# Adjacency tiles fetched by GpSimd, mask loads placed later, expert weights begun by ScalarE between two Gelus

**Profiler page.** The page is one execution under the profiler, slowest core; times in us unless marked ns, Lnnn a source line. Parts: engine busy times, 40 slices in busy tenths (PEclk is TensorE's granted clock), DMA queues, the critical chain, the costliest instruction groups (busy, mean ns, idle before and its releaser), DMA issues.

```text
span 3776.8 us, 46514 instructions
## 1 busy us (share of the span) xinstructions
PE 2216.8 (59%) x14209; PEld 1329.2 (35%) x14209; DVE 1752.7 (46%) x5158; ACT 1199.4 (32%) x2272; POOL 1108.2 (29%) x1197
## 2 busy tenths in 40 slices
PE   0014313676646855676656855576646866795687
PEld 0013211443424432443424432443425433543044
DVE  4223225543664446443664446452665346514713
ACT  1003101344313631344312631235312542363044
POOL 3534532334122422335122422425131521010000
PEclk9977655888868976788868976788868887898588
DMA  3527625732545325723445315724455316402200
GB/s 94 57 48 157 97 37 133 154 74 36 107 115 127 51 33 115 168 73 44 91 125 132 52 31 111 164 82 46 61 138 147 56 25 143 131 11 40 61 1 6
DMA packets 190540, 318.62 MB, mean 84 GB/s; under 512 B 28831, under 2 KB 115100, under 8 KB 190236
## 3 DMA queue, kind: packets, MB, share of 16 engines
q1 hardware_dynamic: 156700, 246.35, 24.2%
q0 software_dynamic: 33536, 68.75, 16.0%
HBM read 271.67 MB, written 42.93 MB: 83 GB/s over the span
## 4 chain that ended last, share of the span: by engine, by line
issue 29%; DVE 29%; PE 21%; DMA 12%; DVEq 5%; ACT 2%; SPq 2%; ACTq 0%; POOL 0%; POOLq 0%
DVE parts L1188 10%; DMA wbuf<-in_L_ffn_W 5%; DMA parts_dram<-parts 3%; PE PY L1554 3%; PE PA L1539 3%; DMA xn<-in_x 3%; PE PA L1542 3%; PE PH L1489 2%; DVE G L919 2%; DVEq L840 2%; DVE score L887 2%; DVE top L891 2%; PE PY L1501 2%; ACT HB L1335 1%; DVE xn L869 1%
## 5 line engine op out<-in xcount | busy, mean ns | idle before, releaser
L786 POOL DMA_INDIRECT G<-table,slot_idx x792 | 822.2, 1038 | 347.6 <-issue 347.6
L1188 DVE CUSTOM_DVE_ANT_0 parts<-PA,mask 128x1024 bf16<-128x1024 f32 x512 | 626.3, 1223 | 403.2 <-issue 403.2
L1335 ACT ACTIVATE HB<-PA 128x1024 f32<-128x1024 f32 x512 | 497.3, 1021 | 489.4 <-PE PA L1542 489.0
L624 POOL TENSOR_TENSOR pool_pad<-pool_pad 1x1 f32<-1x1 f32 x128 | 28.7, 224 | 1759.1 <-DVE expert L1027 549.8
L1516 PE MATMUL PA<-KS,QS 96*128 96x512 bf16 x1024 | 405.4, 492 | 227.8 <-DVE MX L1188 175.1
L1489 PE MATMUL PH<-rows_cols,wbuf 128*128 128x128 f32 x1472 | 261.4, 334 | 381.4 <-DMA wbuf<-in_L_ffn_W 316.5
L1539 PE MATMUL PA<-QS,KS 99*128 99x512 bf16 x1024 | 406.0, 397 | 41.8 <-DMA QS<-mT 36.1
L1318 ACT ACTIVATE HB<-PH,wbuf 128x128 f32<-128x128 f32 x736 | 210.5, 370 | 636.9 <-PE PH L1489 636.9
L1542 PE MATMUL PA<-identb,mask 128*128 128x128 bf16 x4096 | 407.9, 223 | 0.0
L1489 PEld LDWEIGHTS PH<-rows_cols,wbuf 128*128 128x128 f32 x1472 | 231.8, 238 | 439.1 <-DMA wbuf<-in_L_ffn_W 223.3
L1542 PEld LDWEIGHTS PA<-identb,mask 128*128 128x128 bf16 x4096 | 326.4, 100 | 131.5 <-issue 15.2
(11 more groups left out here) (196 smaller groups left out, 2689.1 us busy)
## 6 DMA issues: line engine op xcount, KB each, us to landing
wbuf<-in_L_ffn_W SPq DMA_DIRECT2D x184, 514.0 KB, 5.2
adj_sb<-in_adj SPq DMA_DIRECT2D x64, 512.0 KB, 4.5
adjm<-in_adj SPq DMA_DIRECT2D x64, 512.0 KB
G<-table,slot_idx POOLq DMA_INDIRECT x792
parts_dram<-parts SPq DMA_DIRECT2D x16, 768.0 KB, 7.3
QS<-parts_dram SPq DMA_DIRECT2D x48, 256.0 KB, 8.7
KS<-parts_dram SPq DMA_DIRECT2D x48, 256.0 KB, 8.9
rows_cols<-sorted_x SPq DMA_DIRECT2D x40, 256.0 KB, 5.5
```

The lines of the kernel that those rows point to most:

```text
L786: pool.indirect_dma_start(G[:, t % 2, s, :], None, table, bass.IndirectOffsetOnAxis(slot_idx[:, t, s:s + 1], axis=0), bounds_check=ROWS - ...
L1188: ins = dve.tensor_tensor_reduce(out=junk, in0=psum(ps, step)[:, :], in1=mask[:, t, :], scale=1.0, scalar=LOWEST, op0=ALU.add, op1=ALU.max ...
L1335: act.activation(HB[:, kc % 2, 2 * pr:2 * pr + 2, :], psum(ps, key)[:, :].rearrange("p (h q) -> p h q", h=2), ACT.Exp, scale=float(D) ** - ...
```

**Timings so far.**

| what | before |
|---|---|
| median of three runs | 3773.03 us (3769.39 to 3782.56) |
| profiled execution | 3778.5 us, span 3776.8 us |
| PE (TensorE matmul) busy | 2216.8 us, 59% |
| DVE (VectorE) busy | 1752.7 us, 46% |
| ACT (ScalarE) busy | 1199.4 us, 32% |
| POOL (GpSimd) busy | 1108.2 us, 29% |
| chain that ended last | issue 29%, DVE 29%, PE 21%, DMA 12% |
| hardware queue, software queue | 246.35 MB, 68.75 MB |
| SyncE's queue waiting for a find (L707) | 618.1 us, 32 times |
| SyncE's queue waiting for a mask step (L716) | 489.1 us, 55 times |
| SyncE's queue waiting for "dn" (L682) | 481.2 us, 103 times |
| PE up matmuls waiting for weights (L1489) | 316.5 us, 97 times |

**Computes.**

```python
x = x + _L0_gnn_ref(adj, _layernorm(x), W, b)       # first 25 neighbours: top_k, gather, max, linear, relu
x = x + _L0_ffn_ref(_layernorm(x), Wg, ...)         # 8 experts (128 -> 512 -> 128, exact gelu), the best 2 per node
x = x + _L1_gnn_ref(_layernorm(x), adj, Wq, ...)    # masked attention, 8 heads of 16
x = x + _L1_ffn_ref(_layernorm(x), router_w1, ...)  # 6 experts of three layers, the best 2 per node
```

**Modification.** Three things move. The adjacency tiles of a search (two and on) are issued by GpSimd, after it has seen the slot indices of find t and before it fetches the neighbours of t; a graph's first two tiles stay with SyncE and get semaphores of their own. The load of the next mask tile is placed after the first three score steps of a row tile instead of before all. The weight loads from block 3 on are issued by ScalarE: the list has the load for block j+1 right after "up" j, where the list before had it after "dn" j-2; no wait stands before it, since "up" j being full implies that "dn" j-2 is done.

```diff
             scores.append(("mask", t))
+            scores += [("s", t, h) for h in range(3)]
             if t + 1 < TILES:
                 scores.append(("load_mask", t + 1))
-            scores += [("s", t, h) for h in range(HEADS)]
+            scores += [("s", t, h) for h in range(3, HEADS)]
...
                 blocks.append(("up", j))
+                if j > 1 and j - 2 + WRING < BLOCKS:
+                    blocks.append(("wl", j - 2 + WRING))
             if j > 0:
                 blocks.append(("dn", j - 1))
-                if j - 1 + WRING < BLOCKS:
-                    blocks.append(("wl", j - 1 + WRING))
...
# SyncE
-                    elif kind == "wl":
+                    elif kind == "wl" and step[1] < WRING:
                         j = step[1]
-                        if j >= WRING:
-                            g, last = group_of(j - WRING)
-                            if last:
-                                sp.wait_ge(*is_full(ps, turn, ("y", g)))
-                            else:
-                                sp.wait_ge(*at(ps, turn, "dn", ("dn", j - WRING)))
-                        if j >= WRING:
-                            sp.sem_inc(s_slot, 1)
                         e = sp.value_load(expert[0:1, j:j + 1], min_val=0, max_val=E0 - 1)
-                        sp.dma_start(wbuf[:, j % WRING, :], wpack[e, :, :]).then_inc(S[f"wl{j % WRING}"], 16)
+                        sp.dma_start(wbuf[:, j, :], wpack[e, :, :]).then_inc(S[f"wl{j}"], 16)
...
-                    elif kind == "load_adj":
-                        t = step[1]
-                        sp.wait_ge(*at(ps, turn, "adjf", ("find", t - 2)))
-                        sp.dma_start(adj_sb[:, t % 2, :], adj_v[b + 2, t, :, :]).then_inc(S[f"adj{t % 2}"], 16)
...
# GpSimd, neighbours(ps, turn, b, t)
                 pool.wait_ge(*at(ps, turn, "idx", ("find", t)))
                 held_by(pool, pool_pad, True)
+                if t + 2 < TILES:
+                    pool.dma_start(adj_sb[:, t % 2, :], adj_v[b + 2, t + 2, :, :]).then_inc(S[f"adj{t % 2}"], 16)
...
# ScalarE, after the Gelus of "up"
+                    elif kind == "wl" and step[1] >= WRING:
+                        j = step[1]
+                        e = act.value_load(expert[0:1, j:j + 1], min_val=0, max_val=E0 - 1)
+                        act.dma_start(wbuf[:, j % WRING, :], wpack[e, :, :]).then_inc(S[f"wl{j % WRING}"], 16)
```

More of the change, by code:

```diff
@@ L270, in signals @@
         return [("tab", step, 16)]
-    if k in ("load_adj", "next_adj"):
+    if k == "load_adj":
         return [(f"adj{step[1] % 2}", step, 16)]
+    if k == "next_adj":
+        return [(f"adjn{step[1]}", step, 16)]
     if k in ("load_mask", "next_mask"):
@@ L527, in graph_kernel @@
         s_zero = sem("sorted_rows_zeroed")
-        s_slot = sem("weight_slot_given_up")
         s_bt = sem("bias_columns_copied")
@@ L533, in graph_kernel @@
             "took": "residual_taken", "resx": "residual_loaded", "tab": "table_stored",
-            "adj0": "adjacency_loaded0", "adj1": "adjacency_loaded1", "adjf": "adjacency_used",
+            "adj0": "adjacency_loaded0", "adj1": "adjacency_loaded1", "adjn0": "first_adjacency_loaded0", "adjn1": "first_adjacency_loaded1", "adjf": "adjacency_used",
             "adjm": "mask_adjacency_loaded", "adjmf": "mask_adjacency_used",
@@ L576, in at, with tile_in @@
             return S[name], reached(ps, turn, name, key)
+        def tile_in(ps, turn, t):
+            return at(ps, turn, f"adj{t % 2}", ("load_adj", t)) if t >= 2 else at(ps, turn, f"adjn{t}")
         def psum(ps, key):
@@ L711, in body @@
                             sp.wait_ge(*at(ps, turn, "adjf", ("find", TILES - 2 + t)))
-                        sp.dma_start(adj_sb[:, t, :], adj_v[b + 3, t, :, :]).then_inc(S[f"adj{t}"], 16)
+                        sp.dma_start(adj_sb[:, t, :], adj_v[b + 3, t, :, :]).then_inc(S[f"adjn{t}"], 16)
                     elif kind == "load_mask":
@@ L773, in _, with neighbours @@
             pool.wait_ge(S["out"], 16)
-            def neighbours(ps, turn, t):
+            def neighbours(ps, turn, b, t):
                 if t == 0:
@@ L812, in body @@
                     if kind == "find":
-                        neighbours(ps, turn, step[1])
+                        neighbours(ps, turn, b, step[1])
                     elif kind == "disp":
@@ L885, in find @@
                 which = dve.value_load(degree_class[0:1, t:t + 1], min_val=0, max_val=2)
-                dve.wait_ge(*at(ps, turn, f"adj{t % 2}", ("load_adj", t) if t >= 2 else None))
+                dve.wait_ge(*tile_in(ps, turn, t))
                 dve.scalar_tensor_tensor(out=score[:, :], in0=adj_sb[:, t % 2, :], scalar=0,
@@ L1256, in body @@
                         t = step[1]
-                        act.wait_ge(*at(ps, turn, f"adj{t % 2}", ("load_adj", t) if t >= 2 else None))
+                        act.wait_ge(*tile_in(ps, turn, t))
                         act.activation(edges[:, :], adj_sb[:, t % 2, :], ACT.Abs, accum_out=degree[:, :])
```

**Forecast.** The prediction took each graph's block stretch, with TensorE waiting for expert weights, as the bound: 35 us more per graph, 12 us back, net 23 in seven graphs; 3773 + 165 is about 3940 us, range 3830 to 4050.

**After the run.** New time over old: 1.0613, so slower.

The kernel takes 4006.62 us (median of 9 runs, 3995.18 to 4020.8) beside 3773.89 us (10 runs) of the kernel before: ratio 1.0613, 95% interval 1.0592 to 1.0634. It is 6.1% slower.

A forecast was written before the change was run, and what follows sets the result against it.

The forecast's parts named there:

- The main cause: Block stretch: from block 3 on, weight loads run one after another, each on the path, 35 us more per graph.
- The step of a block: Block stretch: one block's step takes 7.3 us with one load in flight, against 5.3 us before.
- a lone landing of 4.2: Weight loads: with one in flight, a landing estimated at 4.2 us, against a median of 5.2 before.
- The Gelu and the register load: ScalarE's part of a block step: Gelu 1.15 us, then register load and issue 0.8 us.
- "Up" to Gelu: Part of a block step: 1.16 us from the start of the up matmuls to the Gelu.
- What comes back: Block rows: SyncE freed of find and third mask saves 7.0 us of sorted rows, about 5 of first weights.
- The step that failed: Adjacency loads through GpSimd: claimed to come a few microseconds later but stay off the path.
- The first graph, unchanged: First graph's block stretch: paced by finds that share it, so left unchanged in the forecast.
- the sign: Whole kernel: slower, given a chance of 0.81; faster 0.14, within 0.3% 0.05.
- the main term: Block stretch: serial weight loads make it 152 us against 117, 35 us more per graph.
- The forecast's own sum: Whole kernel: net 23 us in each of seven graphs, written as 3773 + 165, about 3940 us.
- The way to the other side: Whole kernel faster, chance 0.14: landings 3.5 us, steps 6.6, 21 us lost, over 25 returned per graph, about 3735 us.

**Why the prediction was right in direction, and near in size partly by luck.**

**The main cause.** The kernel went from 3773.89 to 4006.62 us mainly because the weight loads, moved behind the Gelu of the block before, ran one at a time, as the prediction said. This alone made the kernel before 4.65% slower (3955.67 us); undoing it alone took the changed kernel from 4006.62 to 3724.32 us. It is the place and not the engine: with ScalarE still issuing, but as soon as the slot was free, the kernel took 3735.99 us; with ScalarE's issue left behind the Gelu and a fourth slot added, so that two loads could fly again, 3636.53 us. The Trainium skill, "Trainium Kernel Development and Optimization", section Key Constraints, says that DMAs from the queues of SyncE, ScalarE and GpSimd run on the same 16 engines and that issuing from several saves only the sequencer's issue time; the runs agree: at the same place in the order, ScalarE's issue gave a ratio of 0.9886 and SyncE's 0.9855.

**The step of a block.** The prediction put it at 7.3 us: Gelu 1.15, register load and issue 0.8, a lone landing of 4.2, 1.16 from "up" to Gelu. In the stretch read, the issues follow one another every 6.84 us in the mean. The landing was about right: from issue to "up" it is 4.37 (the median landing is 3.6, and a few late ones raise the mean). The Gelu and the register load were too dear, 1.95 where 0.80 was measured, because the register load hides under the Gelu: most issues follow 0.67 us after its start. "Up" to Gelu was too cheap, 1.16 where the mean is 1.67, since at the lower granted clock it takes 2.11. The block stretch, from the first to the last Gelu of a graph's 23 blocks, went from a mean of 118.0 us to 143.6 in the middle six graphs where 152 was forecast, 25 more and not 35. The Trainium skill, "DMA: Bandwidth & Descriptors", section Anatomy of one DMA, fits a load on GpSimd's path as 2.0 us plus the bytes at 436 GB/s, by which 514 KB would be an estimate of 3.2 us; the shortest landing of a ScalarE or SyncE load here is 3.3, and the median of GpSimd's own 512 KB tiles is 3.9.

**What comes back.** The prediction gave each of seven graphs 12 us back, from sorted rows and first weights that no longer stand behind a find or the third mask. With the late weights in place, the moved masks give 1.1 points, hundredths of the time before (3955.67 to 3916.02 us), some 40 us or under 6 a graph: from a graph's last Exp to the next graph's first Gelu 7.3 us came back, but the stretch did not shrink (144.4 to 145.8 us). Without the late weights they give 3.3 points, from 1 to 0.9668: 8.3 us a graph at the same place and 11.2 in the stretch. So the prediction missed that the mask wait held weight loads within the stretch, and that the late loads would hide that gain. Added to the moved masks, the late loads cost 6.9 points (0.9668 to 1.0355), not 4.65.

**The step that failed.** "The adjacency loads through GpSimd come a few microseconds later but stay off the path." They do not: with them back on SyncE and the rest of the change in place the kernel took 3916.02 instead of 4006.62 us. Without the late weights they cost as well: the moved masks alone give a ratio of 0.9668, with GpSimd's adjacency loads added 0.9855. A tile was issued 10.3 us after the find had used it and not 0.2, ScalarE waited 8.09 us for it in the graph read, and the Exps of attention stood behind. The second half of attention grew from about 107.5 to 115 to 119 us in six graphs, and the first Gelu came 13.5 us later. "The first graph, unchanged" failed with it: its block stretch went from 158.0 to 195.6 us and is 172.2 with the adjacency loads back on SyncE, so the late weights lengthen it too.

**The luck in the size.** Forecast were 245 us lost in seven stretches, 84 back and nothing for the adjacency loads. Measured were 182 lost (weights alone), 40 back (masks added) and 91 lost (adjacency loads added). The first two errors, 63 us too much lost and 44 too much back, cut each other down to 19, and the 91 us left out then carry the sum to 233 where 165 was forecast. So the sign and the main term were understood, but the nearness of the total owes something to two errors of opposite sign. The forecast's own sum is a little off as well, since seven times 23 are 161.

**The way to the other side** asked for steps of 6.6 us and over 25 us back per graph. Steps of 6.8 came; the return did not: it was under 6 beside the late weights and 8.3 and 11.2 without them. Its time was also added up wrongly: 147 us lost and eight times 25 back give about 3720, not 3735.

**What to carry to other kernels.**

Count the loads that can be in flight when an issue is moved, not only the waits it drops: a place later by one block with the same ring of slots took one out here, and the shorter landings in the profile (3.6 us beside 5.2) were a sign of less overlap and not of a gain. An issuing queue runs in order, so look for the wait that holds loads of other kinds behind it: moving the mask loads three steps later was worth 3.3%, the only part of this change that was seen to pay with three slots. And before a load goes to an engine that also gathers, see what that engine has in hand when the buffer comes free, and which engine stands in order behind the data.

**What was not expected of the hardware.**

TensorE's granted clock fell in the block stretch from 0.83 to 0.75 with the same work (456 and 459 recorded matmuls), and its busy time rose from 74.8 to 91.5 us. In the rows, the eight "up" matmuls of most blocks run at one of the two levels of the clock, 2.4 and 1.2 GHz: 1.16 us in one block shown and 2.07 in the next. The idle time just before does not settle which: in the same stretch they took 1.16 us after 3.20 of idle time (at 1728.29) and 2.07 after 0.71 (at 1716.19). Over the whole kernel the up matmuls took 307.9 us instead of 261.4, 5.8 us more per graph. That is part of the 25 and came with the serial loads: with a fourth slot and the issue still behind the Gelu, the median of one up matmul went back from 421 to 275 ns and the clock of the stretch to 0.87. A busier TensorE was here a slower one, not a fuller one.

GpSimd stood 194.3 us before its 48 adjacency issues, 4.0 each, without a wait that the profile names; in the kernel before, 194.1 us of this kind stood ahead of a small operation between the gathers. In the program a drain instruction of GpSimd stands just ahead in both cases; what it waits for was not tried.
